# A transformer layer: Wo turned to bf16 in memory, and feed-forward column sums made by ScalarE, during the second half's projections

**Profiler page.** The page is one execution under the profiler, slowest core; times in us unless marked ns, Lnnn a source line. Parts: engine busy times, 40 slices in busy tenths (PEclk is TensorE's granted clock), DMA queues, the critical chain, the costliest instruction groups (busy, mean ns, idle before and its releaser), DMA issues.

```text
span 3994.4 us, 59781 instructions; the slowest of 8 cores (3912.9 to 3994.4 us)
## 1 busy us (share of the span) xinstructions
PE 3746.0 (94%) x17618; PEld 1725.4 (43%) x17618; DVE 2678.6 (67%) x4040; ACT 1323.4 (33%) x1889; POOL 192.1 (5%) x366
## 2 busy tenths in 40 slices
PE   4999999999999999999999997999988888999999
PEld 3444444444444444444444443444433333434444
DVE  6366666666777787778776662667477777745666
ACT  5244454454566666666661221222100000000000
POOL 0000000000000000000000000000000000000000
PEclk8899999999999999999999998999988888988999
DMA  8545444447333332333489999799966776867886
GB/s 243 102 91 110 95 98 106 99 101 170 72 60 58 57 66 56 62 56 67 95 162 151 179 194 212 168 195 197 195 150 128 125 127 129 180 133 141 165 165 142
DMA packets 206440, 509.40 MB, mean 128 GB/s; under 512 B 20272, under 2 KB 85808, under 8 KB 187696
## 3 DMA queue, kind: packets, MB, share of 16 engines
q0 software_dynamic: 52128, 243.36, 38.5%
q1 hardware_dynamic: 154000, 262.22, 24.0%
HBM read 635.59 MB, written 113.25 MB: 187 GB/s over the span
## 4 chain that ended last, share of the span: by engine, by line
PE 75%; DMA 11%; DVE 5%; SPq 4%; issue 3%; ACT 1%; DVEq 0%; ACTq 0%; POOLq 0%
PE PS L941 38%; PE PS L988 22%; PE PS L1071 6%; PE PS L1053 6%; DMA WR<-wo 4%; DMA xprime<-XR 2%; SPq L852 2%; SPq L846 2%; DVE WS L1350 1%; DMA XS<-x_tm 1%; DMA xb_sp<-XB 1%; PE PS L1030 1%; PE PS L1078 1%; PE PS L1023 1%; DMA XR<-x_fm 1%
## 5 line engine op out<-in xcount | busy, mean ns | idle before, releaser
L941 PE MATMUL PS<-LNX,WR 128*128 128x512 bf16 x6144 | 1492.8, 384 | 3.9 <-ACT LNX L1455 3.2
L941 PEld LDWEIGHTS PS<-LNX,WR 128*128 128x128 bf16 x6144 | 598.5, 99 | 686.6 <-issue 70.4
L1510 ACT ACTIVATE ES<-PS,NB 128x1024 bf16<-128x1024 f32 (+1 forms) x640 | 631.7, 987 | 381.6 <-PE PS L1053 375.0
L988 PE MATMUL PS<-ZA,WR 128*128 128x512 bf16 x2896 | 682.2, 393 | 0.0
L988 PE MATMUL PS<-ZB,WR 128*128 128x512 bf16 x2816 | 641.3, 383 | 12.4 <-DVE WR L1329 12.4
L988 PEld LDWEIGHTS PS<-ZA,WR 128*128 128x128 bf16 x2896 | 292.9, 101 | 363.9 <-issue 61.6
L988 PEld LDWEIGHTS PS<-ZB,WR 128*128 128x128 bf16 x2816 | 277.5, 99 | 353.6 <-issue 42.4
L1053 PE MATMUL PS<-QR,KVS 128*128 128x512 bf16 (+2 forms) x1280 | 341.0, 348 | 0.0
L1071 PE MATMUL PS<-ES,KVS 128*128 128x512 bf16 (+2 forms) x1280 | 340.8, 348 | 0.0
L941 PE MATMUL PS<-ZA,WR 128*128 128x512 bf16 x1280 | 295.6, 385 | 33.1 <-DVE XR L1231 29.6
L1196 DVE TENSOR_TENSOR ACC<-ACC,ES 128x1024 f32<-128x1024 f32 x192 | 234.9, 1223 | 99.3 <-ACT ES L1510 97.4
(11 more groups left out here) (132 smaller groups left out, 3362.0 us busy)
## 6 DMA issues: line engine op xcount, KB each, us to landing
WR<-wqkv POOLq DMA_DIRECT2D x96, 1024.0 KB, 10.2
WR<-wf POOLq DMA_DIRECT2D x128, 544.0 KB, 9.4
WR<-wo POOLq DMA_DIRECT2D x128, 512.0 KB, 12.2
XS<-x_tm SPq DMA_DIRECT2D x32, 1024.0 KB, 12.5
XR<-x_fm SPq DMA_DIRECT2D x128, 256.0 KB, 14.1
xprime<-XR SPq DMA_DIRECT2D x128, 256.0 KB, 13.6
XR<-xprime SPq DMA_DIRECT2D x128, 256.0 KB, 7.5
out_fm<-XR SPq DMA_DIRECT2D x128, 256.0 KB, 6.2
```

The lines of the kernel that those rows point to most:

```text
L941: mm = e.matmul(PJ[p % 2], lhs, rhs, start=k == 0, stop=k == n - 1)
L988: mm = e.matmul(pbank(n, j), half_w(u)[:, k * 128:(k + 1) * 128], rhs, start=k == 0, stop=k == kh - 1)
L1510: e.activation(es(i)[:, 0:n], SC[i % 2][:, 0:n], AF.Exp, bias=NB[:, b:b + 1], scale=RSQ).then_inc(exp_d, 1)
```

**Starting point.**

| | before |
|---|---|
| time, 3 runs | 3941.2, 3965.7, 3967.4 us (median 3965.7) |
| profiled execution, its own time | 3995.9 us |
| its span, slowest core (7) | 3994.4 us |
| spans of the 8 cores | 3912.9 to 3994.4 us |
| granted clock, by core | 0.961 to 0.978 |
| TensorE busy | 3746.0 us (94%) |
| VectorE busy | 2678.6 us (67%) |
| ScalarE busy | 1323.4 us (33%) |
| HBM read, written | 635.59 MB, 113.25 MB |

**Computes.**

```python
x = x + attention(layernorm(x))            # 32 heads of 128, 8 K/V heads, rotary, causal; x [8, 2048, 4096]
def ffn(x):                                 # on layernorm(x)
    out = jnp.einsum('bsd,od->bso', x, W) + bias            # W [4096, 4096]
    xa = jnp.einsum('bsd,erd->ebsr', x, A)                  # A [16, 16, 4096]
    w = coeffs * scales
    upd = jnp.einsum('ebsr,eor,e->bso', xa, Bf, w)
    return out + upd
x = x + ffn(layernorm(x))
```

**Modification.** Wo: GpSimd issues 32 transfers from memory to memory in the second half's projections, which write Wo as bf16 (`wo_b`); the Wo stages load from that. Column sums: a second input, `wn`, holds the feed-forward matrices W and A in rows (34 tiles of 128 rows x 4096 columns). In the second half's projections each is loaded as bf16 into one of two buffers, and four ScalarE copies with scale -1 add up its rows; one VectorE reduction at the end writes QN for all. VectorE's, TensorE's and ScalarE's column-sum work of the feed-forward stage, and the waits on it, go.

```diff
+def SUM_TIME(i):
+    first, last = AT[("start", piece_no("K", 1, 0, 0))] + 26.0, AT[("end", piece_no("Q", 1, 31, 1))] - 70.0
+    return first + (last - first) * i / 33
...
-        if z == 2:
-            out[("colv", ("quad", n))] = (V, start - 1.0, 4.8, ends[0], [("cmb", n, 3)])
-            out[("qn", ("quad", n))] = (A, AT[("colq", n)] + 1.0, 0.3, AT[("colq", n)] + 4.0, [])
-    for w, (kind, H, i) in enumerate(TILES):
-        if kind in ("A", "F") and H == 0:
-            a = AT[("colt", w)]
-            out[("colv", ("tile", w))] = (V, AT[("start", PIECE_AT[(w, 0)])] - 8.0, 4.8, a, [])
-            out[("qn", ("tile", w))] = (A, a + 1.0, 0.3, a + 4.0, [])
+    for i in range(34):
+        for j in range(4):
+            out[("cs", i, j)] = (A, SUM_TIME(i), 1.0, SUM_TIME(i) + 18.0, [("cs", i, j - 1) if j else ("cs", i - 1, 3)] if i or j else [])
+    out[("qn",)] = (V, SUM_TIME(33) + 6.0, 0.4, SUM_TIME(33) + 30.0, [("cs", 33, 3)])
...
+    wt = [AT[("end", tile_done(w - NW) - 1)] if w >= NW else w - 10.0 for w in range(96)]
+    out += [(t, ("w", w)) for w, t in enumerate(wt)]
+    for i in range(34):
+        out.append((SUM_TIME(i) - 22.0, ("csld", i)))
+    for i in range(32):
+        out.append((wt[52 + 40 * i // 32] + 0.1, ("cvo", i)))
...
+    wn = dr("wn", [34, 128, D])
+    wo_b = dr("wo_b", [32, 2, 128, 16 * 128], BF16, "Internal")
+    CSW = sb("CSW", 2 * 4096, BF16, c0 + 16384)
+    QP = sb("QP", 34 * 4, F32, c0)
-    WS = sb("WS", 256, F32)
+    csw = lambda i: CSW[:, i % 2 * 4096:(i % 2 + 1) * 4096]
...  (sync_program, loads of the first residual tiles)
+                    e.wait_ge(qn_d, 1)
...  (gpsimd_program)
+            elif x[0] == "cvo":
+                e.dma_start(wo_b[x[1]], wo[x[1]]).then_inc(cvo_d, 16)
+            elif x[0] == "csld":
+                i = x[1]
+                if i == 0:
+                    e.wait_ge(x_turn, 64)
+                    e.wait_ge(ln_st, 16 * 8)
+                if i >= 1:
+                    e.wait_ge(cs_in, 16 * i)
+                if i >= 2:
+                    e.wait_ge(cs_d, 4 * (i - 1))
+                e.dma_start(csw(i), wn[i]).then_inc(cs_in, 16)
...
+                e.wait_ge(cvo_d, 16 * 32)
                 if kind == "O":
-                    e.dma_start(half_w(u)[:, 0:2048], wo[d, kh]).then_inc(ws_in[slot], 16)
+                    e.dma_start(half_w(u)[:, 0:2048], wo_b[d, kh]).then_inc(ws_in[slot], 16)
...  (tensor_program)
-            elif x[0] == "colq":
-                n = x[1]
-                e.wait_ge(colv_d, N_COLV[("colv", ("quad", n))])
-                if cols:
-                    e.wait_ge(qn_d, cols)
-                for c in (0, 1):
-                    piece_out(e, piece_no("F", 0, PLAN[2][2] - 1, c))
-                e.matmul(PJ[0][:, 0:1], WS[:, 0:128], ONESF[:, 0:1], start=True, stop=False)
-                e.matmul(PJ[0][:, 0:1], WS[:, 128:256], ONESF[:, 0:1], start=False, stop=True)
-                e.matmul(PJ[0][:, 1:2], WS[:, 0:128], ONESF[:, 0:1], start=True, stop=True).then_inc(col_d, 1)
-                cols += 1
...  (vector_program)
+            elif x[0] == "qn":
+                e.wait_ge(cs_d, 4 * 34)
+                e.tensor_reduce(QN[:, :], QP[:, :].rearrange("p (i j) -> p i j", i=34), AX.X, ALU.add).then_inc(qn_d, 1)
...
-            elif x[0] == "colv":
-                what, i = x[1]
...
-                for j in (0, 1):
-                    m = e.tensor_reduce(WS[:, j * 128:(j + 1) * 128], pair[j][:, 0:2048].rearrange("p (k c) -> p c k", k=16),
-                                        AX.X, ALU.add)
-                m.then_inc(colv_d, 1)
...  (scalar_program)
+            elif x[0] == "cs":
+                i, j = x[1], x[2]
+                part = csw(i)[:, j * 1024:(j + 1) * 1024]
+                e.wait_ge(cs_in, 16 * (i + 1))
+                if i == 0 and j == 0:
+                    e.wait_ge(x_nv, 16)
+                e.activation(part, part, AF.Copy, scale=-1.0, accum_out=QP[:, 4 * i + j:4 * i + j + 1]).then_inc(cs_d, 1)
...
+        wn=np.concatenate([f32(L0_ffn_W), f32(L0_ffn_A).reshape(256, D)]).reshape(34, 128, D),
```

More of the change, by code:

```diff
@@ L117, in make_weight_slots @@
 def make_weight_slots():
-    free = [[tile_done(93 + i // 2), 0, 0] for i in range(6)]
-    free += [[PMM[PIECE_AT[(TILE_AT[("O", 0, PLAN[0][2] - 1)], 1)]], 0, 0] for i in (6, 7)]
+    free = [[tile_done(93 + i // 2), 0] for i in range(6)]
+    free += [[PMM[PIECE_AT[(TILE_AT[("O", 0, PLAN[0][2] - 1)], 1)]], 0] for i in (6, 7)]
     loads, out = [0] * NWS, {}
@@ L134, in make_weight_slots @@
             for kh in (0, 1):
-                take(("tile", w, kh), (tile_done(w), 0, w if z == 2 else 0), 1)
+                take(("tile", w, kh), (tile_done(w), 0), 1)
         for n, (zq, d1, d2) in enumerate(QUADS):
             if zq == z:
[L138 to L142, removed]
+                for name, until, load in (("A11", (PMM[(n, 0)], 4 * n + 3), 1), ("A21", (PMM[(n, 3)], 0), 1),
+                                          ("A22", (PMM[(n, 5)], 4 * n + 1), 1), ("A12", (PMM[(n, 2)], 4 * n + 4), 1),
+                                          ("S1", (PMM[(n, 4)], 4 * n + 2), 0), ("S2", (PMM[(n, 1)], 4 * n + 4), 0),
+                                          ("S4", (PMM[(n, 6)], 0), 0)):
                     take((name, n), until, load)
@@ L230, in make_stream @@
         ev.append((nxt + 40, 7, ("stat", H)))
-    for w, (kind, H, i) in enumerate(TILES):
-        if kind in ("A", "F") and H == 0:
-            ev.append((first[PIECE_AT[(w, 0)]] + 12, 8, ("colt", w)))
-    for n, (z, d1, d2) in enumerate(QUADS):
-        if z == 2:
-            ev.append((first[(n, 2)], 8, ("colq", n)))
     ev.sort(key=lambda x: (x[0], x[1]))
@@ L246, in make_stream @@
             stream.append(x)
-            now += {"len": 1, "vtr": 1, "turn": 2.5, "qk": 2, "av": 2, "den": 1, "stat": 16, "colt": 2, "colq": 3}[x[0]] * MM
+            now += {"len": 1, "vtr": 1, "turn": 2.5, "qk": 2, "av": 2, "den": 1, "stat": 16}[x[0]] * MM
             e += 1
@@ L363, in make_items @@
                 early = max(a - 9.0, AT[("start", at[1], 2)] + 3.0)
-            out[("prep", r)] = (V, early, 0.8, a + 0.5, [("mr", H)] + ([("qn", at)] if H == 0 else []))
+            out[("prep", r)] = (V, early, 0.8, a + 0.5, [("mr", H)])
         if kind == "O":
@@ L493, in make_gpsimd_order @@
         out.append((a, ("unit", u)))
-    return in_order([(AT[("end", tile_done(w - NW) - 1)] if w >= NW else w - 10.0, ("w", w)) for w in range(96)] + out)
+    wt = [AT[("end", tile_done(w - NW) - 1)] if w >= NW else w - 10.0 for w in range(96)]
[4 more added lines that the diff above has]
+        out.append((wt[52 + 40 * i // 32] + 0.1, ("cvo", i)))
+    return in_order(out)
 def last_block(G):
@@ L520 @@
 N_XB = nth(SCALAR_ORDER, "xb")
-N_QN = nth(SCALAR_ORDER, "qn")
-N_COLV = nth(VECTOR_ORDER, "colv")
 N_PREP = nth(VECTOR_ORDER, "prep")
-N_FIN, N_COL = {}, {}
+N_FIN = {}
 for _x in VECTOR_ORDER:
@@ L529 @@
         N_FIN[quad_results(_x[1])[("c11", "c22", "c21", "c12").index(_x[0])]] = len(N_FIN) + 1
-for _x in STREAM:
-    if _x[0] in ("colt", "colq"):
-        N_COL[("tile" if _x[0] == "colt" else "quad", _x[1])] = len(N_COL) + 1
 N_TOPK = nth([("topk",) + x[1:] for x in VECTOR_ORDER if x[0] == "top" and TILES[PIECES[x[1]][0]][0] == "K"
@@ L673, in build @@
         "p1_d", "u2_d", "u3_d", "u4_d", "q11_d", "q22_d", "q21_d", "q12_d"))
-    colv_d, col_d, qn_d = sem("colv_d"), sem("col_d"), sem("qn_d")
+    cvo_d, cs_in, cs_d, qn_d = (sem(n) for n in ("cvo_d", "cs_in", "cs_d", "qn_d"))
     rope_t, sum_d, osq_d = sem("rope_t"), sem("sum_d"), sem("osq_d")
@@ L701, in build @@
     pbank = lambda n, j: bank(2 + (PRODUCTS * n + j) % 6)
-    COLB = bank(7)
+    csw = lambda i: CSW[:, i % 2 * 4096:(i % 2 + 1) * 4096]
     def piece_out(e, p):
@@ L712, in slot_free @@
     def slot_free(e, u):
-        slot, (groups, sums, cols), n = WSLOT[u]
+        slot, (groups, sums), n = WSLOT[u]
         e.wait_ge(pmm, groups)
@@ L717, in slot_free @@
             e.wait_ge(cmb_d, sums)
-        if cols:
-            e.wait_ge(colv_d, N_COLV[("colv", ("quad", cols - 1000) if cols >= 1000 else ("tile", cols))])
     def weights_in(e, u):
@@ L902, in tensor_program @@
         e.wait_ge(c_set, 2)
-        cols, quads_done = 0, -1
         for x in STREAM:
@@ L921, in tensor_program @@
                             e.wait_ge(ln_in, 16 * (c + 1))
-                    elif kind == "F" and cols:
-                        e.wait_ge(qn_d, cols)
                 if k == 16 and w >= 96:
@@ L1280, in vector_program @@
                 e.wait_ge(rs2_d, H + 1)
-                e.wait_ge(qn_d, N_QN[("qn", ("tile", TILE_AT[("A", 0, ec)]))])
+                e.wait_ge(qn_d, 1)
                 e.wait_ge(fin_d, len([1 for y in RESULTS if stage_of(y[0], y[1]) < 2 + H]))
```

**Forecast.** The prediction took TensorE to bound the kernel everywhere. Its terms, -96 (quads), -18 (single tiles), -35 (Wo stages) and +30 (projections), sum to -119 us, from 3966 to 3847 us; range 3790 to 3915 us.

**Effect.** The kernel now needs 3.5% less time.

| | before | after |
|---|---|---|
| median of all timed runs | 3966.6 us | 3899.8 us |
| undisturbed runs | 3941 to 3967 us | 3812.6, 3823.6 us |
| profiled execution: its time, its span | 3995.9, 3994.4 us | 3812.6, 3810.7 us |
| granted clock, by core | 0.961 to 0.978 | 0.987 to 0.990 |
| HBM read, written | 635.6, 113.3 MB | 706.9, 146.8 MB |

The ratio of after to before is 0.9646, 95% interval 0.9556 to 0.9737: 3.5% faster. The other two timed runs of after (3976 and 4089 us) had the four cores of one die at a clock of 0.91 to 0.95, and one run of before took 4442 us; the ratio leaves such disturbed runs out, the median doesn't.

A forecast was written before the change was run, and what follows sets the result against it.

The forecast's parts named there:

- The quads: First half's feed-forward: 13 Strassen products no longer halt TensorE behind the VectorE column sum, 7.4 us less each, 96 us for 13.
- The single tiles: First half's feed-forward: the column sums of the eight single tiles go as well, an estimated 18 us less.
- The Wo stages: Wo stages, DMA share 0.95, TensorE idle 70 us: bf16 at the source gives an estimated 35 us of waits back.
- The projections: Second half's projections: DMA share rises from 0.36 to about 0.82, ScalarE gets 136 copies of about 1 us; 30 us charged.
- The danger named for the other side: Second half's projections: late row tiles hold ScalarE before exponentials, 34 tiles cost 170 us, kernel about 4015 us; slower given 0.05.

**Why the prediction was right, and where its terms were off.**

The main cause of the 3.5%: before, TensorE stood still at each of the 13 quads of the first feed-forward until VectorE had added up two weight matrices (7.2 us), and the change took that wait away. With VectorE's reductions left in place, and only what follows them taken out (TensorE's three small products, ScalarE's copy and the waits), the 13 quads fell from 437 to 334 us and the kernel to 0.976 of its time; the whole change brings the quads to 330 us and the kernel to 0.965. A quad here is a group of seven products of half matrices, after which the column sums of two weight matrices were due. The direction and the mechanism were forecast. Three of the sizes were off and their errors partly cancel, so it is in part luck that the total came out so near.

- **The quads.** The forecast took 7.4 us for each, 96 us in all, from the twin stage's 0.225 us for a matmul. They lost 34.2 - 25.7 = 8.5 us each, the first one less, and 107 us in all. The term was too small since the twin stage (the feed-forward of the other half) was read on core 7, where it holds a spell of lower clock: 0.96 over the stretch, and 0.81 from 3540 to 3660 us with TensorE busy throughout. Only core 6 shows the same, and its cause is open. After the change 1299 matmuls take 280 us on core 0, 0.2156 us each at a granted clock of 1.00. In the quad looked at on core 7, 5.4 us are the idle wait, 1.3 us the three fp32 products (the forecast read 1.1 us) and about 2 us the sixteen matmuls behind them, which took 5.6 us in place of 3.6 us; the next such quad came 34.4 us later. The page "TensorE: Matmul & The Clock Gate" of the Trainium skill (Part 1, What's actually happening) has idleness throttle the array to 1.2 GHz and activity release it; the traces agree, with the granted clock at 0.90 over the stretch with stands and 1.00 without them. The 0.81 of cores 6 and 7 with TensorE busy throughout does not fit that rule by itself; there the measurement stands.
- **The single tiles.** They were put at 18 us. Timed between the same weight loads of TensorE they went from 153 to 150 us, and to 147 us with the column sums moved and Wo left fp32, so they gave 3 to 6 us: this term was at least three times too large. On core 0 before, TensorE waited at only one of these eight sums, 3.5 us; at the others it did not stop.
- **The Wo stages.** The forecast was 35 us back from waits. Timed between the same weight loads, they took 903 us with the column sums moved and Wo left fp32, and 852 us with the whole change: 51 us less. With the Wo part alone they were 46 us shorter than before, so the term was too small by a quarter or more. The mechanism (less DMA time for the same weights) held, and more came of it than the forecast named. TensorE's longest waits there were not for weights but for VectorE's additions of residual tiles, which come by the other queue and share the same 16 engines: those tiles landed in 14.1 us before and in 5.6 us after (8.1 us with the Wo part alone), while the DMA share fell from 0.95 to 0.76. VectorE itself had waited 124 us for Wo's weights and 100 us for residual tiles on core 0, and 5 us for both after the change. "DMA: Bandwidth & Descriptors" of the Trainium skill (Queues, rings and completion order) states that each DMA engine takes turns between the queues that have work for it. The traces agree: the residual tiles landed sooner while the weights' queue went from 54% to 33% of the engines' time on core 0.
- **The projections.** The forecast charged 30 us and the stage grew by 31 us, from 1042 to 1073 us. That the two are so near is luck, since the charge had no sum behind it and half of the growth is one stall. The danger named for the other side, row tiles that land late with ScalarE in order before the exponentials, did happen, but once, not at 34 tiles: a tile took 38.7 us to land where its copies stood 22 us behind the issue, ScalarE waited 14 us and TensorE 12.6 us (11.5 to 13.0 us on all 8 cores, at the same place). With the same copies 18 us later in ScalarE's order the stage took 1052 us, 21 us less. Neither part does it alone: the sums alone cost 12 us, the Wo conversion alone nothing (1042.0 us). Of the 10 us that stay with the copies later, 2.4 to 9.4 us, by core, are TensorE's wait for the reload of the activations at the start of the stage, which now lands beside the first row tile; the rest is not assigned. The DMA share was forecast as 0.82 and is 0.70 over the stretch from 1080 to 2030 us, but 0.90 from 905 to 1100 us, and the stall is there, at about 1050 us.
- **The sum.** -119 us was forecast from a median of 3966 us (of runs from 3941 to 3967 us), to 3847 us; the runs that the ratio compares took 3813 and 3824 us, 23 to 34 us less. The quads gave 11 us more than their term and the Wo stages 11 to 16 us more, the single tiles 12 to 15 us less. The second half's feed-forward, which had no term, was 9 us shorter from its first weight load on (457 against 448 us). It took 450 us with the column sums moved and Wo left fp32 and 458 us with the Wo part alone, so this goes with the sums; how is not shown.

**What to carry to other kernels.**

Work on an idle engine is free only until another engine waits for it in order: before moving it elsewhere, look whether the wait alone can go, and price the matmuls behind the wait at the lower clock. Work that is spread over a busy stage needs its data far ahead of its place in the order; take that distance from the slowest landing in the trace (here 38 to 40 us by core), not from the median (20 us). When a stage is full of DMA, fewer bytes read for one queue can pay off in the transfers of the other. And when a stage is timed, take its ends from the work of the engine that bounds it: by the issue of loads, 18 us of the Wo stages' gain were counted with the feed-forward.

**What the runs showed of the hardware.**

- A copy of 128x1024 bf16 elements with its sum on ScalarE takes 1.05 us, and a separate read of the accumulator of 0.19 us follows each, so 136 of them are 169 us and not the 136 us forecast.
- Turning 1 MB (as bf16) from fp32 to bf16 in memory lands in 15.4 us at the median in the projections of core 5, beside 20.0 us for a row tile of the same size to SBUF and 10.3 us for a Wqkv tile; with no row tiles in the queue the conversion lands in 18.4 us on that core, so it is not the row tiles that make it slow.
- The load of 512 KB of Wo (as bf16) lands in 11.2 to 12.2 us from fp32, by core (medians); from bf16, issued from the same queue to the same place, it lands in 5.3 to 6.2 us after the change and in 6.5 to 10.5 us with the Wo part alone. Why these two differ is not shown.
- The 12.6 us stall of TensorE left it at a granted clock of 0.62 for the next 7 us (sixteen matmuls in 5.96 us), so it cost about 2.3 us more than its length.
